# Graph layer plus mixture-of-experts layer on one core: ScalarE empties the count tiles out of PSUM two banks at a time

## The chip, the cores and the metric

One Trainium2 chip, one NeuronCore of it. The metric is the device time of one execution in microseconds; lower is better. Times are quoted in us, durations of single instructions in us or ns as the profile prints them.

## The reference

The input is a graph of 3125 nodes with 256 features each, and 53,125 directed edges sorted by destination. A normalised copy of the features goes through one graph layer, and the result through one mixture-of-experts layer with 16 experts, two per token.

```python
def gnn(feat, W_self, W_neigh, b, src, dst):
    agg = segment_sum(feat[src], dst, num_segments=n)
    deg = segment_sum(ones_like(dst), dst, num_segments=n)
    return feat @ W_self + (agg / maximum(deg, 1.0)[:, None]) @ W_neigh + b

def ffn(x):
    topk_vals, topk_idx = top_k(x @ gate_w + gate_b, 2)
    h = relu(einsum('bsh,ehf->bsef', x, w1) + b1)
    sel = take_along_axis(einsum('bsef,efh->bseh', h, w2) + b2, topk_idx)
    y = x + sum(softmax(topk_vals)[..., None] * sel)
    return layernorm(y) * gamma + beta

x = x + gnn(layernorm(x), ...)
x = x + ffn(layernorm(x), ...)
```

The part that matters here is `agg`: the sum over incoming edges, and the degree.

## The kernel before, in words

The edge sum is done without gathering rows. The 3125 nodes are cut into 25 blocks of 125 (`NB`, `BT`). For a destination block the kernel makes a matrix of edge counts, source node by destination node, and multiplies it with the projected features `HW`; a column of constants in `HW` gives the degree in the same product.

The counts come from one-hot matrices. A group is five destination nodes (`GD`); a block has 25 groups (`BG`). For each group there is one product of two 128-row one-hots (line 1157), which gives a 128 x 125 count tile in PSUM. Four tiles (`QT`) lie side by side in one bank and are called a quad here; a block has seven quads, s = 0 to 6 (`BQ`), the last with a single tile. VectorE makes the one-hots, four tiles at a time in one instruction (`onehots`, line 1472), called a batch here. A block has 25 tiles, so batches and quads run out of step: blocks 4, 8, 12, 16 and 20 begin exactly on a batch, need seven new batches in place of six, and take the seventh for quad 6 alone. Batches live in a ring of five places (`ORING`), of three in the last third.

ScalarE copies each quad from PSUM into an fp16 buffer `AT[j % 2]` in SBUF (`A_evict`, line 898, semaphore `A_out`): seven copies a block, six of 125 x 500 and one of 125 x 125. TensorE then multiplies the 25 slices of `AT` with `HW` (`aggregate`, lines 1206 and 1207, two products a slice).

The gather loop has 25 passes. Pass i builds the count tiles of block i+1 and aggregates block i; TensorE interleaves them: quad 0, a seventh of the aggregation, quad 1, and so on (`build_quad` and `aggregate` in the loop at the end of the list below). Between them it transposes the normalised rows of block i-2 (`turn_xt`, line 1227, after step 2) and multiplies them with the gate (line 1246, at the end of the pass). Every engine runs its own list in the order written; waits are on semaphores, and an engine that waits holds up everything behind it.

In the same loop the expert weights are brought in: 60 pieces, three a pass from pass 1 to 19 and the last three in passes 20 and 21 (`slot_piece`). SP loads a piece, ScalarE writes its high fp16 part (`weight_high`, line 985, semaphore `w_hi`), and VectorE the low part (`weight_low`, line 1565), which waits for the high part. ScalarE's list in a pass is: high part 0, quad 0, normalise the rows of block i-2 (`xt_make`, line 947), quad 1, their high part (`xt_high`, line 970), high part 1, quad 2, copy out the transposed rows (`xtT_out`, line 975), quad 3, squares for the variance of block i-1 (`x1_square`, line 936), high part 2, quads 4, 5 and 6. In passes 12, 17 and 22 two copies for the routing follow at the end (`scale_tokens`, line 955), in passes 13, 18 and 23 five (`scale_blocks`, line 963). VectorE's list is: batches 0 to 2 of the block, the residual rows of block i-1 (`x1_norm`), batch 3, low part 0, batch 4, low part 1, batch 5, low part 2, and batch 6 where there is one; routing steps are sprinkled in. The order of all this is written out by hand; no planner moves it.

PSUM banks 0 to 3 hold quads. Before, quad s of block j goes to bank (7 j + s) % 4, so the ring goes on from block to block, and TensorE may write a quad once the quad four places earlier has been copied out (`pe.wait_ge(A_out, m - 3)`). The aggregation of a block begins when all its quads are out. Block 0 is built earlier, through two other banks.

Of the kernel before, what the change touches and what calls it, by code (L numbers as in the profile page):

```python
# [14 lines left out]
BT = 125  # L15
NB = N // BT
# [3 lines left out]
GD = 5  # L20
NGRP = N // GD
NSEG = 5
BG = BT // GD
QT = 4
PAIR = 2
NQ = NSEG * P // QT
NBATCH = -(-NGRP // QT)
BQ = -(-BG // QT)
ORING = 5
ORING_LATE = 3  # L30
SHRINK_AT = -(-BG * 18 // QT)
# [51 lines left out]
def build(nc, x, src, dst, w_self, w_neigh, gnn_b, gate_w, gate_b, w1, b1, w2, b2, gamma, beta, out):  # L83
    f32, f16, i32, u32 = mybir.dt.float32, mybir.dt.float16, mybir.dt.int32, mybir.dt.uint32
    ALU = mybir.AluOpType
    ACT = mybir.ActivationFunctionType
# [3 lines left out]
    with ctx:  # L90
# [3 lines left out]
        def sem(name):  # L94
            return ctx.enter_context(nc.semaphore(name))
# [114 lines left out]
        AT = [agg_f[:, v * NB * P // 2:(v + 1) * NB * P // 2].bitcast(f16).rearrange("p (h d) -> p h d", d=P) for v in range(2)]  # L210
# [38 lines left out]
        def hot_place(q):  # L249

            return q % ORING if q < SHRINK_AT else (q - SHRINK_AT) % ORING_LATE

# [87 lines left out]
        a = AFTER_GT  # L340
# [30 lines left out]
        PS = ctx.enter_context(nc.psum_tensor("PS", [P, 8, 512], f32))  # L371
        p_A = [PS[:, v, 0:QT * BT] for v in range(4)]
        p_A0 = [PS[:, 6 + v, 0:QT * BT] for v in range(2)]
# [74 lines left out]
        tiles_done = sem("tiles_done")  # L448
        A_out = sem("A_out")
        agg_done = sem("agg_done")  # L450
# [108 lines left out]
        def run_item(job, n, ahead, m):  # L559
# [4 lines left out]
            elif 0 <= k < NITEM:  # L564
                job(k % 4, k // 4)

        def is_last(j):
            return isinstance(j, int) and j == NB - 1

# [15 lines left out]
        def slot_piece(i, r):  # L585

            if i < 1 or i > 21:
                return None
            if i == 20:
                return NPIECE - 3 if r == 0 else None  # L590
            if i == 21:
                return NPIECE - 3 + r if r > 0 else None
            return SLOTS * (i - 1) + r
# [282 lines left out]
        def _(act):  # L876
            a = nc.scalar
# [12 lines left out]
            def A_evict(j, s):  # L890

                if j >= NB:
                    return
                n = min(QT, BG - QT * s)
                act.wait_ge(tiles_done, BG * j + QT * s + n)
                if j >= 2 and s == 0:
                    act.wait_ge(agg_done, j - 1)
                a.activation(AT[j % 2][0:BT, :, QT * GD * s:QT * GD * s + n * GD].rearrange("p h (g l) -> p h g l", l=GD),  # L898
                             (p_A0[s % 2] if j == 0 else p_A[(BQ * j + s) % 4])[0:BT, 0:n * BT].rearrange("p (g h l) -> p h g l", h=NB, l=GD), ACT.Copy).then_inc(A_out, 1)

            for k in range(max(NB + 3, BUILD_AFTER + 2 + BQ)):
                b = k
# [21 lines left out]
                if k == BUILD_AFTER + 2:  # L924
                    act.wait_ge(cleared, 3)
                if 0 <= k - BUILD_AFTER - 2 < BQ:
                    A_evict(0, k - BUILD_AFTER - 2)
# [11 lines left out]
            def xt_make(j):  # L939

                if is_late(j):
                    act.wait_ge(late_scaled, j - NB + 3)
                    act.wait_ge(xtT_made, j)
                    act.wait_ge(xt_lo, j - 1)
                else:
                    act.wait_ge(x1_scaled, j + 1)
                a.activation(xt_of(j), x1_of(j), ACT.Identity, bias=nmr[:, j % 2:j % 2 + 1],
                             scale=rstds[:, j:j + 1]).then_inc(xt_made, 1)
# [17 lines left out]
            def xt_high(j):  # L966

                act.wait_ge(xt_made, j + 1)
                act.wait_ge(xh_stored, DMA * (j + 1))
                a.activation(xh[0:BT, 0, :], xt_of(j), ACT.Copy).then_inc(xt_hi, 1)  # L970
# [6 lines left out]
            def weight_high(n):  # L977

                if n is None:
                    return  # L980
                hi, _, scale, _, stage = weight_piece(n)
                act.wait_ge(w_loaded[n % STAGES], DMA * (n // STAGES + 1))
                if n >= STAGES:
                    act.wait_ge(w_lo, n - STAGES + 1)
                a.activation(hi, stage, ACT.Copy, scale=scale).then_inc(w_hi, 1)  # L985

            act.wait_ge(loop_open, 1)
            for i in range(NB):
                weight_high(slot_piece(i, 0))
                A_evict(i + 1, 0)  # L990
                if i >= 2:
                    xt_make(i - 2)
                A_evict(i + 1, 1)
                if i >= 2:
                    xt_high(i - 2)
                weight_high(slot_piece(i, 1))
                A_evict(i + 1, 2)
                if i >= 2:
                    xtT_out(i - 2)
                A_evict(i + 1, 3)  # L1000
                if 1 <= i < NB - 1:
                    x1_square(i - 1)
                weight_high(slot_piece(i, 2))
                A_evict(i + 1, 4)
                A_evict(i + 1, 5)
                A_evict(i + 1, 6)
                if i in TOKENS_IN:
                    scale_tokens(TOKENS_IN[i])
                if i in BLOCKS_IN:
                    scale_blocks(BLOCKS_IN[i])  # L1010
# [88 lines left out]
        def _(pe):  # L1099
# [38 lines left out]

            def build_quad(j, s):

                m = BQ * j + s
                if j == 0:
                    to = p_A0[s % 2]
                    if s >= 2:
                        pe.wait_ge(A_out, s - 1)
                else:
                    to = p_A[m % 4]
                    pe.wait_ge(A_out, m - 3)
                for g in range(QT * s, min(QT * s + QT, BG)):
                    n = BG * j + g  # L1150
                    q, u = divmod(n, QT)
                    if g == QT * s or u == 0:
                        pe.wait_ge(oh_ready, q + 1)
                    c = g - QT * s
                    r, w = divmod(u, PAIR)
                    hot = oh[hot_place(q)]
                    t.matmul(to[:, c * BT:(c + 1) * BT], hot[:, r, :, w], hot[:, QT // PAIR + r, 0:BT, w],  # L1157
                             start=True, stop=True).then_inc(tiles_done, 1)
# [4 lines left out]
            for b in range(NB):  # L1163
# [11 lines left out]
                if b >= BUILD_AFTER:  # L1175
                    build_quad(0, b - BUILD_AFTER)
            for s in range(NB - BUILD_AFTER, BQ):
                build_quad(0, s)
# [19 lines left out]
            def aggregate(j, s):  # L1198

                if s == 0:  # L1200
                    pe.wait_ge(A_out, BQ * (j + 1))
                    if j >= 2:
                        pe.wait_ge(x1_made, j - 1)
                for h in range(AGG_AT[s], AGG_AT[s + 1]):
                    rows = BT + 1 if h == 0 else BT
                    t.matmul(p_agg[j % 2], AT[j % 2][0:rows, h, :], HW[0:rows, h, D:HS - 1], start=(h == 0), stop=False)  # L1206
                    ins = t.matmul(p_agg[j % 2][:, 0:D], AT[j % 2][0:BT, h, :], HW[0:BT, h, 0:D], start=False, stop=(h == NB - 1))  # L1207
                if s == BQ - 1:
                    ins.then_inc(agg_done, 1)
# [699 lines left out]
```

## Time and profile before

| what | us |
| --- | --- |
| runs: lowest, median, highest | 534.82, 537.28, 540.2 |
| the profiled execution: its span, first to last instruction | 535.5 |
| busy in that span: TensorE, VectorE, ScalarE, GpSimd | 479.3, 420.1, 386.6, 301.8 |
| all 175 copies of quads by ScalarE (line 898), busy | 92.6 |
| granted TensorE clock, mean of the span (1 is 2.4 GHz) | 0.967 |

The profiled execution's own time is not listed apart from the runs; its span is 1.8 us below their median. In the timeline view each row gives the start and the time taken, the engine, the line and operation, and out<-in with its shape; in square brackets, if the engine was idle just before, for how long and what ended that. A row with x3 is three instructions in succession, and its time is that of all of them. The next instruction of an engine usually starts about 0.1 us before the end of the one ahead is recorded.

### The profile page before, as it was taken

What the parts mean: (1) busy time and instruction counts of PE and PEld (TensorE: products, weight loads), DVE (VectorE), ACT (ScalarE), POOL (GpSimd) and SP (SyncE); (2) the same over time, 40 slices, a digit from 0 to 9 for tenths busy, and PEclk for the clock granted to TensorE, in tenths of its full rate; (3) what the DMA queues carried; (4) which work ended last, traced back from release to release, by engine and by line L of the source; (5) the groups of instructions that cost most, each with busy time, mean ns of one, the idle gap of its engine ahead of it and who ended that gap; (6) DMA issues with size and microseconds to landing.
All of it is one profiled execution on the core that took longest, in us unless ns stands there. A gap on an engine that the chain in (4) does not pass through costs nothing.

```text
span 535.5 us, 14555 instructions
## 1 busy us (share of the span) xinstructions
PE 479.3 (89%) x5149; PEld 415.1 (78%) x5149; DVE 420.1 (78%) x1050; ACT 386.6 (72%) x965; POOL 301.8 (56%) x468
## 2 busy tenths in 40 slices
PE   1799989999999999999935899999999999999891
PEld 0455559899888988989834899998998999988671
DVE  4789677888989989989768578887777777765777
ACT  1455648889888988977752788887888888888420
POOL 5684003564545555455302477778877777663485
PEclk9999989999999999999975899999999999999996
DMA  9410022444453444421130233343333233222995
GB/s 214 110 36 1 1 80 80 151 134 135 133 151 115 130 138 124 122 80 37 34 117 16 69 99 104 110 116 109 115 105 111 90 103 106 65 65 69 243 262 157
DMA packets 45403, 56.69 MB, mean 106 GB/s; under 512 B 5672, under 2 KB 38176, under 8 KB 45331
## 3 DMA queue, kind: packets, MB, share of 16 engines
q1 hardware_dynamic: 37842, 39.41, 26.1%
q0 software_dynamic: 6464, 15.46, 9.9%
q10 hardware_dynamic: 1025, 0.89, 0.8%
q8 instruction: 42, 0.69, 0.6%
q14 instruction: 30, 0.25, 0.1%
HBM read 39.73 MB, written 17.99 MB: 108 GB/s over the span
## 4 chain that ended last, share of the span: by engine, by line
PE 59%; DMA 12%; DVE 10%; ACT 9%; issue 6%; POOL 2%; SPq 2%; ACTq 0%; DVEq 0%; POOLq 0%
PE PS L1314 14%; PE PS L1326 13%; PE PS L1206 7%; PE PS L1207 7%; PE PS L1125 6%; PE PS L1157 4%; DMA arena<-xh_tab,tok_of 4%; DMA W<-z_tab 4%; DMA xh_tab<-arena 3%; PE PS L1302 3%; ACT W L985 2%; DVE W L1472 2%; ACT AGG L898 2%; PE PS L1114 2%; DVE W L1565 1%
## 5 line engine op out<-in xcount | busy, mean ns | idle before, releaser
L1206 PE MATMUL PS<-arena,AGG 125*128 125x257 f16 (+1 forms) x625 | 147.5, 274 | 0.0
L1207 PE MATMUL PS<-arena,AGG 125*128 125x256 f16 x625 | 146.8, 272 | 0.0
L898 ACT ACTIVATE AGG<-PS 125x500 f16<-125x500 f32 (+1 forms) x175 | 92.6, 544 | 29.0 <-PE PS L1157 26.5
L1314 PE MATMUL PS<-arena,AGG 128*128 128x128 f16 x1536 | 97.4, 220 | 1.6 <-issue 1.2
L1326 PE MATMUL PS<-AGG,arena 128*128 128x256 f16 x768 | 95.8, 273 | 0.2 <-issue 0.2
L795 POOL DMA_INDIRECT arena<-xh_tab,tok_of x64 | 74.7, 1167 | 37.4 <-DVE tok_of L1746 15.0
L1314 PEld LDWEIGHTS PS<-arena,AGG 128*128 128x128 f16 x1536 | 89.5, 99 | 2.4 <-issue 1.6
L801 POOL DMA_INDIRECT z_tab<-arena,meta_of x64 | 73.3, 1146 | 28.9 <-issue 18.2
L1472 DVE TENSOR_TENSOR W<-table,arena 128x1024 f16<-128x1024 f16 x119 | 81.2, 700 | 2.9 <-PE PS L1157 2.8
L1041 ACT ACTIVATE arena<-PS,arena 128x128 f32<-128x128 f32 x256 | 73.2, 369 | 9.6 <-PE PS L1314 3.4
L1326 PEld LDWEIGHTS PS<-AGG,arena 128*128 128x128 f16 x768 | 72.8, 98 | 8.9 <-issue 0.5
L1817 DVE TENSOR_TENSOR arena<-arena 128x512 f16<-128x512 f32 x64 | 44.3, 692 | 42.6 <-ACT arena L1050 42.2
L1206 PEld LDWEIGHTS PS<-arena,AGG 125*128 125x128 f16 (+1 forms) x625 | 60.7, 97 | 6.9
L1207 PEld LDWEIGHTS PS<-arena,AGG 125*128 125x128 f16 x625 | 60.9, 98 | 5.8
L1157 PE MATMUL PS<-W 128*128 128x125 f16 x473 | 54.0, 222 | 6.0 <-DVE W L1472 3.2
L1565 DVE SCALAR_TENSOR_TENSOR W<-W 128x512 f16<-128x512 f32 x60 | 43.1, 718 | 14.9 <-ACT W L985 14.5
L824 POOL TENSOR_TENSOR arena<-arena 125x256 f16<-125x256 f32 x25 | 20.0, 802 | 57.1 <-ACT arena L970 57.1
L1050 ACT ACTIVATE arena<-arena 128x512 f16<-128x512 f32 x64 | 40.4, 632 | 15.5 <-PE PS L1326 15.4
L1804 DVE COPY AGG<-W 128x2048 f16 x64 | 45.8, 716 | 6.3 <-PE PS L1314 3.9
L1157 PEld LDWEIGHTS PS<-W 128*128 128x128 f16 x473 | 38.1, 100 | 11.0 <-issue 4.1
L1033 ACT ACTIVATE arena<-PS 128x512 f16<-128x512 f16 x64 | 37.8, 590 | 10.7 <-PE PS L1302 10.7
L1810 DVE COPY AGG<-W 128x2048 f16 x64 | 44.8, 700 | 0.0
(265 smaller groups left out, 847.0 us busy)
## 6 DMA issues: line engine op xcount, KB each, us to landing
W<-in_L_ffn_w SPq DMA_DIRECT2D x60, 256.0 KB, 3.1
W<-z_tab SPq DMA_DIRECT2D x5, 896.0 KB
out<-AGG SPq DMA_DIRECT2D x25, 125.0 KB
xh_tab<-arena SPq DMA_DIRECT2D x25, 125.0 KB
out<-W SPq DMA_DIRECT2D x5, 448.0 KB
W<-in_x SPq DMA_DIRECT2D x2, 784.0 KB
AGG<-out SPq DMA_DIRECT2D x6, 224.0 KB
arena<-xh_tab,tok_of POOLq DMA_INDIRECT x64
```

What stands on the lines that cost most here:

```text
L795: g.indirect_dma_start(xsr[:, n % 4, :].bitcast(f16), None, xh_tab[:, :], bass.IndirectOffsetOnAxis(ap=tok_of[:, n:n + 1], axis=0)).then_i ...
L801: g.indirect_dma_start(z_tab[:, :], bass.IndirectOffsetOnAxis(ap=meta_of[:, n:n + 1], axis=0), yo[:, n % 4, :], None, bounds_check=2 * N - ...
L898: a.activation(AT[j % 2][0:BT, :, QT * GD * s:QT * GD * s + n * GD].rearrange("p h (g l) -> p h g l", l=GD), (p_A0[s % 2] if j == 0 else p ...
L1041: ins = a.activation(hr[:, s % 2, c * P:(c + 1) * P], p_h[s % 2][:, c * P:(c + 1) * P], ACT.Relu, bias=b1e[:, s % 2, c:c + 1], scale=1.0 / ...
L1157: t.matmul(to[:, c * BT:(c + 1) * BT], hot[:, r, :, w], hot[:, QT // PAIR + r, 0:BT, w], start=True, stop=True).then_inc(tiles_done, 1)
L1206: t.matmul(p_agg[j % 2], AT[j % 2][0:rows, h, :], HW[0:rows, h, D:HS - 1], start=(h == 0), stop=False)
L1207: ins = t.matmul(p_agg[j % 2][:, 0:D], AT[j % 2][0:BT, h, :], HW[0:BT, h, 0:D], start=False, stop=(h == NB - 1))
L1314: ins = t.matmul(p_h[s % 2][:, c * P:(c + 1) * P], w1e[:, s % 2, wa, k, c * P:(c + 1) * P], xT[:, s % 2, xa, k, :], start=(y == 0), stop=( ...
L1326: ins = t.matmul(p_y[s % 2], h[:, s % 2, c * P:(c + 1) * P], w2e[:, s, wa, c, :], start=(y == 0), stop=(y == len(terms) - 1))
L1472: v.tensor_tensor(oh[hot_place(q)][:, :, :, :], table[:, :, 0:PAIR].unsqueeze(1).to_broadcast([P, rows, P, PAIR]), edges[:, q, :, :].rearr ...
L1565: v.scalar_tensor_tensor(lo, stage, scale, hi, ALU.mult, ALU.subtract).then_inc(w_lo, 1)
L1804: v.tensor_copy(w1e[:, s % 2, :, :, :].rearrange("p a k f -> p (a k f)"), W1[:, bass.ds(e, 1), :, :, :].rearrange("p e a k f -> p (e a k f ...
```

## The change

Blocks 1 to 24 are copied out with four instructions in place of seven: quads 0 and 1, 2 and 3, 4 and 5 in one copy each of 125 x 1000, which reads two neighbouring banks (`A_evict_pair`), and quad 6 alone as before. A pair waits for the last tile of its second quad. To keep the two banks of a pair neighbours, quad s of any block now goes to bank s % 4; what TensorE has to wait for before it writes a bank follows from a small count (`evicted`, `BANK_BEFORE`). A pair stands where the copy of its first quad stood. Block 0 is as it was.

```diff
+EVICTS = -(-BQ // 2)
+BANK_BEFORE = [4, 5, 6, 3]
...
+        def evicted(j, s):
+
+            return s + 1 if j == 0 else BQ + EVICTS * (j - 1) + s // 2 + 1
...
-                             (p_A0[s % 2] if j == 0 else p_A[(BQ * j + s) % 4])[0:BT, 0:n * BT].rearrange("p (g h l) -> p h g l", h=NB, l=GD), ACT.Copy).then_inc(A_out, 1)
+                             (p_A0[s % 2] if j == 0 else p_A[s % 4])[0:BT, 0:n * BT].rearrange("p (g h l) -> p h g l", h=NB, l=GD), ACT.Copy).then_inc(A_out, 1)
+
+            def A_evict_pair(j, s):
+
+                if j >= NB:
+                    return
+                act.wait_ge(tiles_done, BG * j + QT * (s + 2))
+                if j >= 2 and s == 0:
+                    act.wait_ge(agg_done, j - 1)
+                a.activation(AT[j % 2][0:BT, :, QT * GD * s:QT * GD * (s + 2)].rearrange("p h (q g l) -> p q g h l", q=2, l=GD),
+                             PS[0:BT, s % 4:s % 4 + 2, 0:QT * BT].rearrange("p q (g h l) -> p q g h l", h=NB, l=GD), ACT.Copy).then_inc(A_out, 1)
...
                 weight_high(slot_piece(i, 0))
-                A_evict(i + 1, 0)
+                A_evict_pair(i + 1, 0)
                 if i >= 2:
                     xt_make(i - 2)
-                A_evict(i + 1, 1)
                 if i >= 2:
                     xt_high(i - 2)
                 weight_high(slot_piece(i, 1))
-                A_evict(i + 1, 2)
+                A_evict_pair(i + 1, 2)
                 if i >= 2:
                     xtT_out(i - 2)
-                A_evict(i + 1, 3)
                 if 1 <= i < NB - 1:
                     x1_square(i - 1)
                 weight_high(slot_piece(i, 2))
-                A_evict(i + 1, 4)
-                A_evict(i + 1, 5)
+                A_evict_pair(i + 1, 4)
                 A_evict(i + 1, 6)
...
-                m = BQ * j + s
...
-                    to = p_A[m % 4]
-                    pe.wait_ge(A_out, m - 3)
+                    to = p_A[s % 4]
+                    if s >= 4:
+                        pe.wait_ge(A_out, evicted(j, s - 4))
+                    elif j >= 2:
+                        pe.wait_ge(A_out, evicted(j - 1, BANK_BEFORE[s]))
...
-                    pe.wait_ge(A_out, BQ * (j + 1))
+                    pe.wait_ge(A_out, evicted(j, BQ - 1))
```

The lists of TensorE, VectorE, GpSimd and SP keep their order; only ScalarE's list changes. First place: ScalarE's list in pass 3, which builds block 4, before the change. L985 is a high part of a weight piece, L898 a copy of quads out of PSUM, L947 and L970 the normalised rows and their high part, L975 the transposed rows, L936 the squares; `tiles_done` counts finished count tiles.

```order
L985 ACTIVATE W<-W 128x512 [waits w_lo,w_loaded2]
L898 ACTIVATE AGG<-PS 125x25x20 [waits agg_done,tiles_done]
L947 ACTIVATE arena<-AGG,arena,rstds 125x256 [waits x1_scaled]
L898 ACTIVATE AGG<-PS 125x25x20 [waits tiles_done]
L970 ACTIVATE arena<-arena 125x256 [waits xh_stored,xt_made]
L985 ACTIVATE W<-W 128x512 [waits w_lo,w_loaded3]
L898 ACTIVATE AGG<-PS 125x25x20 [waits tiles_done]
L975 ACTIVATE arena<-PS 128x250 [waits xtT_made]
L898 ACTIVATE AGG<-PS 125x25x20 [waits tiles_done]
L936 ACTIVATE arena<-AGG,arena 125x256 [waits xtT_made,xt_lo,x1_scaled,x1_mean]
```

The same stretch in the changed kernel, where L914 is a pair, L904 the single quad, L1001 the high part of a weight piece, L963 and L986 the normalised rows and their high part, L991 the transposed rows and L952 the squares:

```order
L1001 ACTIVATE W<-W 128x512 [waits w_lo,w_loaded2]
L914 ACTIVATE AGG<-PS 125x8x25x5 [waits agg_done,tiles_done]
L963 ACTIVATE arena<-AGG,arena,rstds 125x256 [waits x1_scaled]
L986 ACTIVATE arena<-arena 125x256 [waits xh_stored,xt_made]
L1001 ACTIVATE W<-W 128x512 [waits w_lo,w_loaded3]
L914 ACTIVATE AGG<-PS 125x8x25x5 [waits tiles_done]
L991 ACTIVATE arena<-PS 128x250 [waits xtT_made]
L952 ACTIVATE arena<-AGG,arena 125x256 [waits xtT_made,xt_lo,x1_scaled,x1_mean]
L1001 ACTIVATE W<-W 128x512 [waits w_lo,w_loaded0]
L914 ACTIVATE AGG<-PS 125x8x25x5 [waits tiles_done]
L904 ACTIVATE AGG<-PS 125x25x5 [waits tiles_done]
```

The copy of quads 0 and 1 now stands ahead of the normalised rows, and that of quads 2 and 3 ahead of the transposed rows; both wait for a later tile than the copy that stood there. The copy also walks its elements in another order: before, the innermost run that it writes is 20 elements, now 5, as it was for quad 6.

Second place: ScalarE's list from the end of pass 12 into pass 13, before the change. L955 are the two routing copies.

```order
L985 ACTIVATE W<-W 128x512 [waits w_lo,w_loaded3]
L898 ACTIVATE AGG<-PS 125x25x20 [waits tiles_done] x2
L898 ACTIVATE AGG<-PS 125x25x5 [waits tiles_done]
L955 ACTIVATE AGG<-AGG,tok 125x5x128 [waits rows_hot]
L955 ACTIVATE AGG<-AGG,tok 125x5x128
L985 ACTIVATE W<-W 128x512 [waits w_lo,w_loaded0]
L898 ACTIVATE AGG<-PS 125x25x20 [waits agg_done,tiles_done]
L947 ACTIVATE arena<-AGG,arena,rstds 125x256 [waits x1_scaled]
```

The same stretch in the changed kernel, where L971 are the two routing copies:

```order
L1001 ACTIVATE W<-W 128x512 [waits w_lo,w_loaded3]
L914 ACTIVATE AGG<-PS 125x8x25x5 [waits tiles_done]
L904 ACTIVATE AGG<-PS 125x25x5 [waits tiles_done]
L971 ACTIVATE AGG<-AGG,tok 125x5x128 [waits rows_hot]
L971 ACTIVATE AGG<-AGG,tok 125x5x128
L1001 ACTIVATE W<-W 128x512 [waits w_lo,w_loaded0]
L914 ACTIVATE AGG<-PS 125x8x25x5 [waits agg_done,tiles_done]
L963 ACTIVATE arena<-AGG,arena,rstds 125x256 [waits x1_scaled]
```

Behind the routing copies the normalised rows of pass 13 stand behind a pair that waits for quad 1, not behind a copy that waits for quad 0.

## Rows read from the trace of the kernel before

**Rows 1.** Busy time by stage: the stretch of the passes that bring in weights.
```profile
core 0: us, PE busy (x) PEld busy (x) DVE busy (x) ACT busy (x) POOL busy (x), PEclk, DMA share, GB/s
89.10:232.10 143.00, 138.25 (x1472) 124.50 (x1471) 127.81 (x298) 124.86 (x285) 77.03 (x164) 1.00 0.43 130
```
**Rows 2.** Waits of TensorE for one-hots: us in total, times, longest.
```profile
PE PS L1157 <- DVE W L1472: 3.2, 5, 1.2
...
PE PS L1157 <- DVE oh_extra L1472: 1.4, 3, 0.9
```
**Rows 3.** Waits of VectorE for high parts, and of ScalarE for count tiles.
```profile
DVE W L1565 <- ACT W L985: 14.5, 19, 1.4
...
ACT AGG L898 <- PE PS L1157: 26.5, 40, 2.2
```
**Rows 4.** Timeline, TensorE: count tiles at passes 3 to 7 (first row block 4).
```profile
96.65 0.39 PE L1157 MATMUL PS<-oh_extra 128*128 128x125 f16 x4
...
97.75 0.40 PE L1157 MATMUL PS<-W 128*128 128x125 f16 x4
...
100.20 0.39 PE L1157 MATMUL PS<-W 128*128 128x125 f16 x4
...
103.73 0.22 PE L1157 MATMUL PS<-W 128*128 128x125 f16 x1 [0.48 <-DVE W L1472]
...
112.32 0.39 PE L1157 MATMUL PS<-W 128*128 128x125 f16 x4
...
119.84 0.27 PE L1157 MATMUL PS<-W 128*128 128x125 f16 x2
...
127.36 0.34 PE L1157 MATMUL PS<-oh_extra 128*128 128x125 f16 x3
```
**Rows 5.** Timeline, ScalarE: pass 3.
```profile
100.40 0.38 ACT L975 ACTIVATE arena<-PS 128x250 f32<-128x250 f32 x1
100.67 0.58 ACT L898 ACTIVATE AGG<-PS 125x500 f16<-125x500 f32 x1
101.14 0.51 ACT L936 ACTIVATE arena<-AGG,arena 125x256 f32<-125x256 f32 x1
...
101.63 0.63 ACT L985 ACTIVATE W<-W 128x512 f16<-128x512 f32 x1
```
**Rows 6.** Timeline, VectorE: low part and one-hots of passes 3, 5 and 6.
```profile
102.29 0.69 DVE L1565 SCALAR_TENSOR_TENSOR W<-W 128x512 f16<-128x512 f32 x1 [0.93 <-ACT W L985]
102.90 1.28 DVE L1472 TENSOR_TENSOR W<-table,arena 128x1024 f16<-128x1024 f16 x2
...
118.57 0.68 DVE L1472 TENSOR_TENSOR W<-table,arena 128x1024 f16<-128x1024 f16 x1
...
126.09 0.69 DVE L1472 TENSOR_TENSOR oh_extra<-table,arena 128x1024 f16<-128x1024 f16 x1
```
**Rows 7.** Groups of ScalarE's instructions by shape: busy us, mean ns of one, idle before.
```profile
L898 ACT ACTIVATE AGG<-PS 125x500 f16<-125x500 f32 x150 | 85.9, 586 | 22.1 <-PE PS L1157 21.6
...
L955 ACT ACTIVATE AGG<-AGG,tok 125x640 f16<-125x640 f16 x10 | 9.5, 1021 | 4.6 <-DVE AGG L1655 4.6
...
L898 ACT ACTIVATE AGG<-PS 125x125 f16<-125x125 f32 x25 | 7.3, 291 | 6.9 <-PE PS L1157 4.9
...
L1077 ACT ACTIVATE AGG<-PS 96x1000 f16<-96x1000 f16 x3 | 2.8, 999 | 0.1
```
**Rows 8.** Timeline, TensorE: the start of block 12.
```profile
158.94 0.39 PE L1157 MATMUL PS<-oh_extra 128*128 128x125 f16 x4 [0.25 <-DVE oh_extra L1472]
```
**Rows 9.** Timeline, ScalarE: routing copies at the end of pass 12, and pass 13.
```profile
174.72 1.90 ACT L955 ACTIVATE AGG<-AGG,tok 125x640 f16<-125x640 f16 x2
176.49 0.60 ACT L985 ACTIVATE W<-W 128x512 f16<-128x512 f32 x1
```
**Rows 10.** Busy time by stage: the stretch around the first routing copies.
```profile
168.00:190.00 22.00, 21.93 (x236) 19.84 (x235) 19.58 (x55) 21.24 (x50) 10.60 (x23) 1.00 0.41 126
```
**Rows 11.** Timeline, TensorE: the transposes in pass 5.
```profile
115.66 0.38 PE L1227 MATMUL PS<-ident,arena 125*128 125x125 f32 x2
```

## The prediction

> **What bounds the kernel now.** I read the slices of the page first: the change touches only the gather loop, and there TensorE is busy in nine tenths of nearly every slice at the full granted clock. Then busy time by stage: in the 143 us in which weights are brought in, TensorE is busy 138.25, VectorE 127.81, ScalarE 124.86 [rows 1]. TensorE bounds the loop, at a granted clock of 1.00, so at 2.4 GHz. The other two have only a tenth of slack, and TensorE reads what both make.
>
> Then the waits. Inside the loop TensorE loses time to one-hots: 4.6 us in eight waits [rows 2]. Why are one-hots late, when VectorE has slack? The answer is one line lower: VectorE stands 14.5 us, 19 times, before a low part of a weight piece, waiting for ScalarE's high part [rows 3], and the next one-hots are queued behind it. ScalarE in its turn stands 26.5 us before copies of quads, waiting for TensorE's tiles [rows 3], with the high parts queued behind those. So there is a ring: TensorE's tiles, ScalarE's copy, ScalarE's high part, VectorE's low part, VectorE's one-hots, TensorE's tiles.
>
> Last the timeline, to see the ring once round in pass 3, which builds block 4. Quad 3 ends at 100.20 + 0.39 = 100.59 [rows 4]. ScalarE starts its copy at 100.67, the squares at 101.14, high part 2 at 101.63, which ends at 102.26 [rows 5]. VectorE starts low part 2 at 102.29 after 0.93 us of waiting, and the seventh batch at 102.90 [rows 6]; a batch takes 0.68, so it ends at 103.58. TensorE's quad 6 starts at 103.73 after 0.48 us idle [rows 4]: 0.15 us from the end of a batch to the tile. An ordinary pass takes 119.84 - 112.32 = 7.52 us [rows 4].
>
> **The change, part by part.**
>
> *What a pair costs.* No pair is in this trace. From 125 to 500 elements a copy grows from 291 to 586 ns [rows 7], 0.79 ns an element, so 1000 elements come to about 0.98 us. A copy of 1000 elements out of PSUM elsewhere takes 0.999 [rows 7]. The pair writes in runs of five elements; quad 6 does so already and its 291 ns fit the same line. From far away: 640 strided elements cost 1021 ns [rows 7], 1.6 ns an element, which would make a pair 1.6 us. I take 1.00, the nearest row, with 0.98 and 1.6 as ends; a gain below 0.98 I exclude, as the number of elements is unchanged. The next instruction starts about 0.1 before the recorded end, so a pair takes 0.90 of the queue, and a single copy 0.47 (100.67 to 101.14) [rows 5].
>
> *What is saved.* Three times a pass 2 x 0.47 - 0.90 = about 0.04 to 0.1 us of ScalarE's time. It lands where ScalarE waits for tiles anyhow (the 26.5 us [rows 3]) and moves no end. I count nothing for it.
>
> *What comes later.* Before, quad 3's copy ran as soon as its tiles were there, and quad 2 and the transposed rows were already out. Now both quads go out together when quad 3 is ready, and the transposed rows (step 0.27, 100.40 to 100.67 [rows 5]) stand behind them. From quad 3's end to high part 2 there were 0.47 + 0.49; now 0.90 + 0.27 + 0.49. High part 2 comes 0.90 + 0.27 - 0.47 = 0.70 us later. High part 1 moves too: quad 1 ends 97.75 + 0.40 - 96.65 = 1.50 us into the pass [rows 4], and the pair, the normalised rows and their high part follow it. VectorE has 0.93 us of idle before low part 2, and that is used up; but it cannot start ahead of the high part, so the one-hots behind it are 0.70 later. Who waits for them?
>
> *Term A: quad 6 of blocks 4, 8, 12, 16 and 20.* Its batch stands directly behind low part 2, and TensorE waits for it already (the first of the five is 103.73 [rows 4]). No slack is left: 5 x 0.70 = 3.5 us.
>
> *Term B: the first tiles of a block.* Block 8's first batch ends at 126.09 + 0.69 = 126.78, its tile starts at 127.36 [rows 4, 6]: 0.58, less the 0.15 that the tile needs, 0.43 of slack, and 0.70 - 0.43 = 0.27 us are lost. Block 7 starts its second tile on the new batch, 0.06 later: 119.90 - (118.57 + 0.68) - 0.15 = 0.50, so 0.20 lost [rows 4, 6]. I take 0.2 for eight blocks of this kind (3, 4, 6, 7, 8, 10, 11, 14): 1.6 us. Block 12 waits at its start already [rows 8]: the full 0.70. Blocks 5, 9 and 13 follow a quad 6 that already waited and lose nothing more. Together 2.3.
>
> *Term C: passes with routing copies.* ScalarE's idle time in a pass now lies in one place, before the pair of quads 0 and 1: with the chain above it would end high part 0 some 0.35 us into the next pass and wait until 1.50. The two routing copies take 176.49 - 174.72 = 1.77 [rows 9], 0.6 more than that. The normalised rows then end some 3.6 us into the pass, and TensorE's transpose, 115.66 - 112.32 = 3.34 into it [rows 4, 11], waits 0.35. Before, they stood behind a single copy of quad 0. Two such sets of two passes lie among the weights: 4 x 0.35 = 1.4. A wait here shortens the next one for one-hots, so I count half, 0.7; ends 0 and 2.8.
>
> *Banks.* TensorE gets two waits in new places. The first tiles of a block wait for the pair of quads 4 and 5 of the block before, the aggregation for quad 6. In pass 3 the chain is: pair at 100.67, transposed rows 101.57, squares 101.84, high part 2 at 102.33, pair 102.85 to 103.85, quad 6 to about 104.05. Undisturbed, the next pass starts at 96.65 + 7.52 = 104.17. The cover is thin, 0.1 to 0.3 us, but it holds; where the one-hots delay the pass it is wider. Cost nothing; if the cover is gone, 0.2 a pass, some 4 us.
>
> *Sum.* 3.5 + 2.3 + 0.7 = 6.5 us. It is made against an execution of 535.5 us span; the runs' median lies 1.8 above that span, and I put the sum on the median: 537.3 + 6.5 = 543.8. With a pair of 1.6 the shift is 1.3: A 6.5, B 8 x 0.8 + 1.3 = 7.7, C 2.8, together 17, or 554.
>
> *A rule against the trace.* The Trainium skill (Perfetto Trace Analysis, section Optimizing Scalar/DVE Operations) says that grouping into larger operations helps if the engine is saturated, and that where ScalarE or VectorE aren't saturated but cause bubbles elsewhere, breaking up instructions may let work finish sooner. By its first half the change would gain what the saved time gives (the second rival below); by its second half it loses. ScalarE's idle time before the copies puts this kernel in the second half, except around the routing copies.
>
> **The rivals.**
>
> *Only the waits that exist already grow, and only in part.* The later one-hots meet slack that I don't see, as one-hots are made up to five batches ahead. For it: outside the eight waits nothing is late now [rows 2]. Against it: the slack at the start of blocks 7 and 8 is read from rows, and it is smaller than the shift. Term A alone: 537.3 + 3.5 = 540.8.
>
> *ScalarE is the bound after all, and the change relieves it: faster.* Around the first routing copies ScalarE is busy 21.24 of 22.00 us [rows 10]. If the saved time brought high parts forward, the waits for one-hots would shrink, by 4.6 us at most [rows 2]: 532.7. It decides from the point where high part 2 comes earlier than now, that is where ScalarE is so far behind that quad 3 is done before its turn. In pass 3 ScalarE starts quad 3's copy 0.08 after its tiles, so it isn't behind there.
>
> *The pair is slow or the banks come free too late: ScalarE becomes the bound.* If strided writes cost what the routing copies pay, or the thin cover of the banks fails, each pass pays. 537.3 + 6.5 + 4 = 547.8 to 554. For it: the 1021 ns row; against it: quad 6's 291 ns.
>
> **How the numbers follow.** The forecast has a chance of 0.55, the first rival 0.27, the faster one 0.06, the last 0.12. One per cent, 5.4 us, is about what a measurement of this kernel can tell from no change. The forecast lies just beyond it; about a quarter of its chance falls within. Faster by over 1% would need more than all waits for one-hots: 0.04. Within 1%: the first rival, what is left of the second and the forecast's share, 0.42. Slower by over 1%: 0.54. The range from 538 to 551 takes in the first rival, the forecast with C at either end, and the failed cover; it leaves out the faster case and the slowest pair.
>
> **What would show it.** Right: three pairs a pass at about 1.0 us; ScalarE idle once a pass, before the first pair; high part 2 about 0.7 later after quad 3's end; TensorE idle about 1.2 us before quad 6 of block 4 in place of 0.48, and 0.2 to 0.3 before the first tiles of blocks 6 to 8; waits of TensorE for one-hots of some 10 us in place of 4.6; nothing changed before and after the loop. Wrong: TensorE's waits for one-hots not longer, a pair far from 1.0 us, or TensorE waiting for banks (`A_out`) every pass.

## The result, and the profile after

The changed kernel takes 550.14 us (median of 4 runs, 549.04 to 550.4) where the kernel before takes 537.10 beside it (the median of its four runs; the 537.28 ahead of the prediction is the upper of the two in the middle): a ratio of 1.0237, 95% interval 1.0203 to 1.0272. That is 13 us slower; 6.5 were forecast, with 551 as the upper end of the range. The profiled execution has a span of 548.3 us, 12.8 more than the one of before.

Busy time by stage places the loss. The stretch of the passes that bring in weights took 143 us [rows 1] and takes 155 now. TensorE's busy time in it grew by 4 us, ScalarE's by 8, although ScalarE has three instructions fewer in each pass.

```profile
core 0: us, PE busy (x) PEld busy (x) DVE busy (x) ACT busy (x) POOL busy (x), PEclk, DMA share, GB/s
89.00:244.00 155.00, 142.57 (x1471) 124.16 (x1470) 125.05 (x298) 132.94 (x230) 75.24 (x164) 1.00 0.39 119
```

The groups of ScalarE's instructions by shape say why ScalarE is busier. A pair takes 1.294 us. It had been priced at 1.00 from [rows 7].

```profile
L914 ACT ACTIVATE AGG<-PS 125x1000 f16<-125x1000 f32 x72 | 93.2, 1294 | 30.5 <-PE PS L1172 30.4
```

TensorE's waits in the loop, which were 4.6 us for one-hots [rows 2], are put down by the profile to one-hots with 7.2 us (the first and the last row), to copies of quads with 4.0 (L904 and L914), and to the normalised rows, which the transposes read, with 5.2 (L963).

```profile
PE PS L1172 <- DVE W L1487: 5.6, 4, 1.5
PE PS L1242 <- ACT arena L963: 5.2, 4, 3.9
...
PE PS L1172 <- ACT AGG L904: 2.2, 5, 0.4
PE PS L1172 <- ACT AGG L914: 1.8, 9, 0.2
...
PE PS L1172 <- DVE oh_extra L1487: 1.6, 2, 1.4
```

Two of these rows need care. Of the 5.2 us before transposes, 3.9 are one wait after the loop that the kernel before has too; three waits in the loop are new. Of the 2.2 us put down to L904, the copy of quad 6, one wait stands in block 0, in both kernels. The other four, 1.7 us, stand before the first tiles of blocks 4, 8, 16 and 20, which in the code wait for the pair of quads 4 and 5 and for a batch, not for quad 6. Here are ScalarE's last two copies of block 3 and the batch for block 4:

```profile
94.89 1.29 ACT L914 ACTIVATE AGG<-PS 125x1000 f16<-125x1000 f32 x1
...
96.06 0.28 ACT L904 ACTIVATE AGG<-PS 125x125 f16<-125x125 f32 x1
```
```profile
95.64 0.69 DVE L1487 TENSOR_TENSOR oh_extra<-table,arena 128x1024 f16<-128x1024 f16 x1
```

The bank was free at 96.18 and the batch ended at 96.33. The tile starts at 96.47 (next fences), about 0.15 us after the batch, the same delay as before quad 6. So these four are waits for one-hots: 8.9 us in the loop for one-hots, and 1.8 us, the row of L914, in nine waits for a bank.

VectorE's waits for high parts went from 14.5 us in 19 waits [rows 3] to 31.5 in 35:

```profile
DVE W L1580 <- ACT W L1001: 31.5, 35, 1.4
```

The same pass as before, the one that builds block 4, in the timeline: TensorE's first tiles of block 4, quad 3, quad 6 and the start of block 5; then ScalarE from the pair of quads 2 and 3 to high part 2 (L1001); then VectorE's low part 2 (L1580) and the batches behind it.

```profile
96.47 0.39 PE L1172 MATMUL PS<-oh_extra 128*128 128x125 f16 x4 [0.43 <-ACT AGG L904]
...
100.11 0.39 PE L1172 MATMUL PS<-W 128*128 128x125 f16 x4
...
104.67 0.22 PE L1172 MATMUL PS<-W 128*128 128x125 f16 x1 [1.38 <-DVE W L1487]
...
105.74 0.39 PE L1172 MATMUL PS<-W 128*128 128x125 f16 x4
```
```profile
100.66 1.29 ACT L914 ACTIVATE AGG<-PS 125x1000 f16<-125x1000 f32 x1
101.83 0.36 ACT L991 ACTIVATE arena<-PS 128x250 f32<-128x250 f32 x1
102.08 0.51 ACT L952 ACTIVATE arena<-AGG,arena 125x256 f32<-125x256 f32 x1
...
102.57 0.63 ACT L1001 ACTIVATE W<-W 128x512 f16<-128x512 f32 x1
```
```profile
103.23 0.69 DVE L1580 SCALAR_TENSOR_TENSOR W<-W 128x512 f16<-128x512 f32 x1 [1.13 <-ACT W L1001]
103.84 2.49 DVE L1487 TENSOR_TENSOR W<-table,arena 128x1024 f16<-128x1024 f16 x4
```

From the end of quad 3 (100.11 + 0.39 = 100.50) to the start of high part 2 are 2.07 us; before they were 101.63 - 100.59 = 1.04 [rows 4, 5]. So high part 2 comes 1.03 us later, and TensorE stands 1.38 us before quad 6 where it stood 0.48 [rows 4]. The pass takes 9.27 us, from 96.47 to 105.74, where it took 8.16 (table below).

An ordinary pass shows a second ring. Here is ScalarE in the pass that builds block 6, from its one wait, for quad 1, to the pair of quads 4 and 5, and TensorE's first tiles of blocks 6 and 7.

```profile
115.30 1.30 ACT L914 ACTIVATE AGG<-PS 125x1000 f16<-125x1000 f32 x1 [0.98 <-PE PS L1172]
116.48 0.59 ACT L963 ACTIVATE arena<-AGG,arena,rstds 125x256 f32<-125x256 f32 x1
117.10 0.42 ACT L986 ACTIVATE arena<-arena 125x256 f16<-125x256 f32 x1
117.42 0.61 ACT L1001 ACTIVATE W<-W 128x512 f16<-128x512 f32 x1
117.94 1.28 ACT L914 ACTIVATE AGG<-PS 125x1000 f16<-125x1000 f32 x1
...
120.37 1.28 ACT L914 ACTIVATE AGG<-PS 125x1000 f16<-125x1000 f32 x1
```
```profile
113.71 0.44 PE L1172 MATMUL PS<-W 128*128 128x125 f16 x4 [0.19 <-ACT AGG L914]
114.87 0.39 PE L1172 MATMUL PS<-W 128*128 128x125 f16 x4
...
121.71 0.49 PE L1172 MATMUL PS<-W 128*128 128x125 f16 x4 [0.20 <-ACT AGG L914]
```

ScalarE runs without a gap from 115.30 to 121.65, where the pair of quads 4 and 5 ends; TensorE's next block starts at 121.71, because its first two banks are free then. The list is 6.4 us long, and quad 1 ends 1.55 us after the block's start (114.87 + 0.39 - 113.71): 8.0 us a pass, where TensorE's own work takes 7.52 [rows 4].

### The profile page after: what moved, and what is told of

It reads as the page before. It is cut to its first block, busy times and chain, and to the rows that moved or that the text cites. A ratio compares the mean times of both kernels' runs of the same rounds, so it can differ in the third digit from the quotient of the medians.

```text
span 548.3 us, 14480 instructions
## 1 busy us (share of the span) xinstructions
PE 483.3 (88%) x5149; PEld 413.2 (75%) x5149; DVE 416.9 (76%) x1050; ACT 397.1 (72%) x893; POOL 301.2 (55%) x468
## 4 chain that ended last, share of the span: by engine, by line
PE 57%; ACT 14%; DVE 8%; DMA 7%; issue 7%; POOL 5%; ACTq 0%; SPq 0%; DVEq 0%; POOLq 0%
PE PS L1329 13%; PE PS L1341 12%; PE PS L1221 7%; PE PS L1222 7%; PE PS L1172 5%; ACT AGG L914 5%; DMA arena<-xh_tab,tok_of 4%; PE PS L1138 4%; PE PS L1317 2%; ACT W L1001 2%; DMA W<-z_tab 1%; ACT arena L963 1%; DMA W<-in_dst 1%; PE PS L1127 1%; ACT AGG L971 1%
## 5 line engine op out<-in xcount | busy, mean ns | idle before, releaser
L914 ACT ACTIVATE AGG<-PS 125x1000 f16<-125x1000 f32 x72 | 93.2, 1294 | 30.5 <-PE PS L1172 30.4
L801 POOL DMA_INDIRECT arena<-xh_tab,tok_of x64 | 73.3, 1145 | 37.4 <-DVE tok_of L1761 14.9
L807 POOL DMA_INDIRECT z_tab<-arena,meta_of x64 | 74.6, 1166 | 29.4 <-issue 19.6
L1487 DVE TENSOR_TENSOR W<-table,arena 128x1024 f16<-128x1024 f16 x119 | 79.3, 686 | 1.4 <-PE PS L1172 1.3
L1580 DVE SCALAR_TENSOR_TENSOR W<-W 128x512 f16<-128x512 f32 x60 | 41.6, 694 | 31.6 <-ACT W L1001 31.5
L830 POOL TENSOR_TENSOR arena<-arena 125x256 f16<-125x256 f32 x25 | 16.1, 643 | 68.1 <-ACT arena L986 68.1
L1172 PEld LDWEIGHTS PS<-W 128*128 128x128 f16 x473 | 36.9, 98 | 16.4 <-ACT AGG L914 9.6
```

The source lines that it names most:

```text
L801: g.indirect_dma_start(xsr[:, n % 4, :].bitcast(f16), None, xh_tab[:, :], bass.IndirectOffsetOnAxis(ap=tok_of[:, n:n + 1], axis=0)).then_i ...
L807: g.indirect_dma_start(z_tab[:, :], bass.IndirectOffsetOnAxis(ap=meta_of[:, n:n + 1], axis=0), yo[:, n % 4, :], None, bounds_check=2 * N - ...
L914: a.activation(AT[j % 2][0:BT, :, QT * GD * s:QT * GD * (s + 2)].rearrange("p h (q g l) -> p q g h l", q=2, l=GD), PS[0:BT, s % 4:s % 4 + ...
L1487: v.tensor_tensor(oh[hot_place(q)][:, :, :, :], table[:, :, 0:PAIR].unsqueeze(1).to_broadcast([P, rows, P, PAIR]), edges[:, q, :, :].rearr ...
```

## The experiments

All times are medians; the ratio is against the kernel before on the same chip, whose median was 537.10 us beside the change, 536.23 beside the first four experiments and 535.83 beside the other four.

| kernel | us | ratio, 95% interval | a pair | passes of blocks 4, 5, 6, 7, 8 | blocks 2 to 24 |
| --- | --- | --- | --- | --- | --- |
| before | 537.10 to 535.83 | 1 | | 8.16, 7.52, 7.52, 7.53, 8.23 | 172.9 |
| the change | 550.14 | 1.0237, 1.0203 to 1.0272 | 1294 ns | 9.27, 7.97, 8.01, 8.29, 9.27 | 186.2 |
| pair of quads 4 and 5 alone | 538.83 | 1.0045, 1.0020 to 1.0071 | 1308 ns | 8.20, 7.53, 7.52, 7.53, 8.48 | 174.7 |
| pairs of quads 0 to 3 alone | 548.64 | 1.0245, 1.0216 to 1.0274 | 1297 ns | 9.27, 7.61, 8.01, 8.63, 9.27 | 185.3 |
| two copies per pair | 541.08 | 1.0100, 1.0066 to 1.0134 | 2 x 589 ns | 8.86, 7.52, 7.58, 8.34, 8.87 | 178.8 |
| before, element order alone | 541.75 | 1.0096, 1.0065 to 1.0127 | | 8.62, 7.52, 7.52, 7.53, 8.68 | 176.0 |
| pair in runs of 40 | 542.37 | 1.0117, 1.0053 to 1.0181 | 1001 ns | 8.81, 7.52, 7.52, 8.28, 8.80 | 177.7 |
| the change, high part 2 first | 546.73 | 1.0197, 1.0137 to 1.0258 | 1297 ns | 8.43, 7.97, 8.13, 8.35, 8.49 | 181.1 |
| before, high part 2 first | 534.10 | 0.9956, 0.9921 to 0.9991 | | 7.52, 7.53, 7.52, 7.53, 7.61 | 169.8 |
| runs of 40 and high part 2 first | 534.75 | 0.9968, 0.9938 to 0.9999 | 996 ns | 8.27, 7.52, 7.52, 7.53, 8.06 | 170.8 |

The passes are the us from a block's first count tile to the next block's, in the profiled execution; the last column is from block 2's first tile to block 24's.

**One-hots or banks: pairs at one end only.** First the pair of quads 4 and 5 alone, then the pairs of quads 0 to 3 alone.

```diff
-                A_evict_pair(i + 1, 0)
+                A_evict(i + 1, 0)
                 if i >= 2:
                     xt_make(i - 2)
+                A_evict(i + 1, 1)
...
-                A_evict_pair(i + 1, 2)
+                A_evict(i + 1, 2)
                 if i >= 2:
                     xtT_out(i - 2)
+                A_evict(i + 1, 3)
```

> The changed kernel with quads 4 and 5 alone copied as a pair; quads 0 to 3 are copied singly, at the places of the kernel before, and the banks are those of the changed kernel. Theory of the one-hots (the loss comes from ScalarE's high part 2 of a weight piece being written later after quad 3, and from the one-hots queued behind it): high part 2 is as early as before, so 537 us, within 2 us. Theory of the banks (the loss comes from the next block's first quad waiting for the pair of quads 4 and 5): most of the 13 us stays, 543 us or more, and TensorE waits for the pair at the start of a block.

538.83 us, 0.45% above before. The theory of the banks expected 543 or more, and it falls in that form: a pair of quads 4 and 5 costs little where nothing ahead of it is late. Only one wait of TensorE is put down to a pair:

```profile
136.38 0.22 PE L1176 MATMUL PS<-W 128*128 128x125 f16 x1 [0.80 <-ACT AGG L916]
```

That is quad 6 of block 8, whose bank was freed by the copy of quad 2 3.2 us before, while its batch ended 0.15 us before; so it is again a wait for the seventh batch. Of the 1.8 us by which the loop grew, 0.8 lie behind the routing copies: the passes of blocks 14 and 19 take 7.90 and 8.13 us against 7.51 and 7.69. This kernel also has the new order of banks, so that order by itself accounts for no more than these 0.45%.

```diff
-                A_evict_pair(i + 1, 4)
+                A_evict(i + 1, 4)
+                A_evict(i + 1, 5)
```

> The changed kernel with quads 4 and 5 copied singly; quads 0 and 1, and 2 and 3, stay pairs. Theory of the one-hots: high part 2 is as late as in the changed kernel, 546 to 550 us. Theory of the banks: the copies of quads 4 and 5 free their banks one by one, and most of the loss goes, 541 us or less.

548.64 us, a ratio of 1.0245: all of the loss is there without the pair of quads 4 and 5. Before count tiles TensorE waits for one-hots alone now, 11.0 us of it, and none of its waits for a copy of quads grew:

```profile
PE PS L1175 <- DVE W L1490: 7.4, 11, 1.5
...
PE PS L1175 <- DVE oh_extra L1490: 3.6, 8, 1.2
```

**Price or place.** The pair's place and wait, but two copies of 500 in the old element order.

```diff
-                a.activation(AT[...].rearrange("p h (q g l) -> p q g h l", q=2, l=GD), PS[0:BT, s % 4:s % 4 + 2, ...], ACT.Copy).then_inc(A_out, 1)
+                for c in range(s, s + 2):
+                    ins = a.activation(AT[...].rearrange("p h (g l) -> p h g l", l=GD), p_A[c % 4][...], ACT.Copy)
+                ins.then_inc(A_out, 1)
```

> The changed kernel with each pair written as two copies of 500 elements, in the element order of the kernel before, at the pair's place and behind the pair's wait. Theory of the price (the pair's 1.29 us in place of 1.00 makes about half of the loss): two copies take 0.94 of the queue where the pair takes 1.17, high part 2 comes about 0.75 later than before instead of 1.0, and the time is 543 to 545 us, the sum that was forecast. Theory of the place alone (waiting for the second quad does it, whatever the copy costs): 548 to 550 us.

541.08 us, 5.4 above before by the ratio; two of the 0.47 steps are 0.94. The expectation was 543 to 545, so its direction held and its size was somewhat high. With the price gone more than half of the loss goes; the place alone costs 1.0%.

**What makes the pair dear.** The kernel before, with the element order of the pair in its single copies.

```diff
-                ....rearrange("p h (g l) -> p h g l", l=GD), ....rearrange("p (g h l) -> p h g l", h=NB, l=GD), ACT.Copy)
+                ....rearrange("p h (g l) -> p g h l", l=GD), ....rearrange("p (g h l) -> p g h l", h=NB, l=GD), ACT.Copy)
```

> The kernel before, single copies and all, with only the order of elements in a copy changed: runs of five as in the pair, not of twenty. If the order of elements makes the pair dear (1.1 ns an element in place of 0.79), a copy of 500 goes from 586 to 680 ns or more, and the time to 538 to 541 us. If the second bank or the length does it, the copy stays at 586 ns, within 15, and the time at 537 us.

A copy of 500 elements takes 737 ns where it took 586 [rows 7], and quad 6, which has one group and so the same order either way, stays at 288:

```profile
L898 ACT ACTIVATE AGG<-PS 125x500 f16<-125x500 f32 x150 | 107.1, 737 | 18.2 <-PE PS L1157 17.7
...
L898 ACT ACTIVATE AGG<-PS 125x125 f16<-125x125 f32 x25 | 7.2, 288 | 3.6 <-PE PS L1157 3.6
```

The order makes the copy dear, not the second bank. It costs the kernel before 0.96% by itself, 541.75 us, a little over the expected 541.

Then the pair with its elements walked node by node, so that it writes runs of 40. For that the four tiles of a bank lie 128 columns apart, and the eight tiles of a pair at one stride.

```diff
-                    t.matmul(to[:, c * BT:(c + 1) * BT], ...)
+                    t.matmul(to[:, c * P:c * P + BT], ...)
...
-                ....rearrange("p h (q g l) -> p q g h l", q=2, l=GD), ...
+                ....rearrange("p h (g l) -> p h g l", l=GD), ...
```

> The changed kernel with the four tiles of a bank laid 128 columns apart in place of 125, so that a pair can be walked node by node and writes runs of 40 elements in place of 5; places and waits of the copies are those of the changed kernel. Theory of the element order (runs of five make the pair dear, as in the run with the order alone): a pair takes 0.98 to 1.02 us, high part 2 comes 0.70 later than before, 541 to 543 us, like the run with two copies. Rival (the length or the second bank makes it dear): the pair stays near 1.29 us and the time at 548 to 550.

The pair takes 1001 ns, as expected, and the time is 542.37 us:

```profile
L914 ACT ACTIVATE AGG<-PS 125x1000 f16<-125x1000 f32 x72 | 72.0, 1001 | 38.3 <-PE PS L1172 38.2
```

This copy reads runs of five out of PSUM and the pair of the change reads whole banks in sequence; so it is the writing in short pieces that costs. The Trainium skill (Advanced Engine Details and Errata, section Memory Cachelines) says that SBUF serves successive accesses at full rate as long as they stay in one 16-byte line, and that an access to another line pays. Five fp16 elements are 10 bytes, and the next run lies 256 bytes on; the 151 ns more for 100 runs in place of 25 agree with the rule in direction.

**Two rings.** High part 2 ahead of the pair of quads 2 and 3, in the changed kernel.

```diff
                 weight_high(slot_piece(i, 1))
+                weight_high(slot_piece(i, 2))
                 A_evict_pair(i + 1, 2)
...
-                weight_high(slot_piece(i, 2))
                 A_evict_pair(i + 1, 4)
```

> The changed kernel with high part 2 moved from behind the squares to ahead of the pair of quads 2 and 3; nothing else. Theory of the one-hots alone: high part 2 no longer waits for quad 3, and the loss goes, 537 us or less. Theory of two rings of nearly equal length: the one-hot waits go (the blocks 4, 8, 12, 16 and 20 lose nothing more), but ScalarE's own list from quad 1 to the pair of quads 4 and 5 is still 6.4 us long, so that the ordinary passes still take 7.9 to 8.0 us with TensorE waiting for the banks: 542 to 546.

546.73 us, just above the range of the theory of two rings. Its pattern is there: one-hots are gone from TensorE's waits but for one of 1.5 us before quad 6 of block 12, the passes of blocks 4 and 8 fell from 9.27 to 8.43 and 8.49, and the ordinary ones stay at 7.97 to 8.35 with fourteen waits for the banks of a pair. What the theory had left out is the first row, the transposes, which wait nine times for the normalised rows (one of 3.9 us, after the loop, is there in every kernel):

```profile
PE PS L1242 <- ACT arena L963: 6.6, 9, 3.9
...
PE PS L1172 <- ACT AGG L914: 2.9, 14, 0.2
```

**A version that beats both.** The same move in the kernel before.

```diff
                 weight_high(slot_piece(i, 1))
+                weight_high(slot_piece(i, 2))
                 A_evict(i + 1, 2)
...
-                weight_high(slot_piece(i, 2))
                 A_evict(i + 1, 4)
```

> The kernel before, single copies, with only high part 2 moved from behind the squares to ahead of quad 2. Theory of the one-hots: VectorE's waits for high parts before low part 2 go, quad 6 of blocks 4, 8, 12, 16 and 20 waits less, and the time falls by 2 to 4.6 us, to 532 to 534.5. Rival (VectorE itself, not ScalarE, sets when the one-hots come): no change, 535 to 537.

534.10 us, 0.44% below before; 1.7 us by the medians, just under what was expected, and 2.4 by the ratio, its small end. The pass of block 4 is an ordinary one now. In it VectorE's low part 2 no longer waits, and quad 6 starts without a gap:

```profile
101.61 0.68 DVE L1565 SCALAR_TENSOR_TENSOR W<-W 128x512 f16<-128x512 f32 x1
102.21 2.48 DVE L1472 TENSOR_TENSOR W<-table,arena 128x1024 f16<-128x1024 f16 x4
```
```profile
103.83 0.22 PE L1157 MATMUL PS<-W 128*128 128x125 f16 x1
...
104.91 0.28 PE L1157 MATMUL PS<-W 128*128 128x125 f16 x2
```

VectorE's waits for high parts did not go, though: they are 13.2 us in 18 waits, where they were 14.5 in 19 [rows 3]. What fell is TensorE's five waits before quad 6, from 3.9 us together to 1.7, of which block 12 has 1.5.

Last, both repairs on the changed kernel: pairs in runs of 40, and high part 2 first.

> Both together on the changed kernel: pairs written in runs of 40 and high part 2 ahead of the pair of quads 2 and 3. Theory of two rings: ScalarE's list is 0.8 us shorter than the pass needs, so no waits for banks, and the one-hots come as early as in the kernel before with high part 2 moved; 532 to 535 us. Theory that any pair costs time by waiting for its second quad: 539 us or more.

534.75 us. By the times, pairs cost nothing that can be told once they are cheap and the urgent instruction stands ahead of them; they gain nothing over single copies either. In the profile the passes of blocks 4 and 8 are still 8.27 and 8.06 us, longer than with single copies.

## Why the prediction was right in its direction and short in its size

**What bounds the loop: right.** TensorE bounds it, and it loses time by waiting for one-hots that stand behind low parts, which stand behind high parts, which stand behind copies. Moving high part 2 alone, in two kernels, removed most of the waits before quad 6: 7.0 us fell to 2.1 in the changed kernel, 3.9 to 1.7 in the kernel before.

**What a pair costs: wrong, and this is the step that failed.** The prediction drew a line through 291 and 586 ns and said that quad 6, which writes in runs of five already, fits it. The line mixed two patterns: the copy of 125 writes runs of five, that of 500 runs of twenty. With runs of five a copy of 500 takes 737, and from there to 1294 for 1000 are 1.11 ns an element, not 0.79. The stated ends, 0.98 and 1.6 us, held the value; the choice of the nearest row did not.

**The shift of high part 2: mis-sized by that.** 0.70 was the forecast, 1.03 was measured in pass 3. A pair takes 1.17 of the queue in place of 0.90. With pairs of 1.00 us (runs of 40) the shift in that pass is 0.65.

**Where the loop lost time.** From block 2's first tile to block 24's, TensorE runs the same 1795 instructions in both kernels, so the steps from each start to the next can be laid side by side. They add up to 13.4 us more: 3.1 before quad 6, 6.0 before and in the first quads of blocks, 3.5 before and in the transposes and 0.9 before the gate products; the rest comes to -0.2.

**Term A: near its size by luck.** TensorE's waits before quad 6 of blocks 4, 8, 12, 16 and 20 were 0.48, 0.55, 1.22, 0.66 and 0.95 us and are 1.38, 1.32, 1.51, 1.41 and 1.37. That is 3.1 more, where 3.5 were forecast. But with the shift as measured, the same working gives 5 x 1.03 = 5.2. It took the shift of pass 3 for all five passes. Before the change high part 2 started 1.04, 1.11, 1.20, 1.22 and 1.76 us after quad 3's end in these five; after it, 1.96 in that of block 16 and 2.06 to 2.08 in the others. So the later passes had less to lose. With pairs of 1.00 us, the price that was assumed, the five waits grew by 1.8 us and not by 3.5. Too small a shift and too full a count made up for each other.

**Term B: far too small, and in part another wait.** It gave 2.3 us, for one-hots; the first quads lost 6.0. The 0.2 to 0.3 that the prediction expected before the first tiles of blocks 6 and 7 are there, as 0.19 and 0.20, but they are waits for a bank. Block 7's first tile starts at 121.71; its batch was there 2.3 us before:

```profile
118.70 0.68 DVE L1487 TENSOR_TENSOR W<-table,arena 128x1024 f16<-128x1024 f16 x1
```

Nine blocks start so (3, 6, 7, 10, 14, 15, 18, 19 and 23), and each loses 0.34 to 0.36 us there, 3.1 together. The waits for one-hots grew elsewhere: blocks 4, 8, 16 and 20 now stand 0.42 to 0.43 us at their start, and block 12, for which the full 0.70 was counted, stands 0.25 as it did before. Ordinary passes, as those of blocks 5, 6, 9 and 10, were forecast to lose 0.2 us at most and lose 0.44 to 0.49: with pairs of 1.29 us ScalarE's own list became a second ring, nearly as long as that of the one-hots. The prediction had this as its last rival, the banks that come free too late, at a chance of 0.12. The two rings don't add up: without late banks the loss stays (pairs of quads 0 to 3 alone, 1.0245), and without late one-hots before quad 6 most of it stays (high part 2 first, 1.0197). A cheaper pair shortens both.

**Term C: seen, and larger than counted.** In the four passes behind routing copies, those that build blocks 14, 15, 19 and 20, the transposes came 0.69, 0.42, 0.62 and 0.27 us later, 2.0 together; 0.7 was counted, with 2.8 as the end. In the first of them:

```profile
185.37 0.60 ACT L963 ACTIVATE arena<-AGG,arena,rstds 125x256 f32<-125x256 f32 x1
```
```profile
186.02 0.43 PE L1242 MATMUL PS<-ident,arena 125*128 125x125 f32 x2 [0.53 <-ACT arena L963]
```

The normalised rows end at 185.97, 4.0 us into a pass that began at 181.96, where 3.6 were forecast. In the other passes the transposes lost a further 1.5 us, for which the sum had no term. With pairs of 1.00 us almost nothing of this is left: 0.3 us over all passes.

**What no term held.** 0.9 us lie before the gate product in the pass that builds block 11; most of it is a wait for VectorE's routing steps (0.7 us).

**The sum at the assumed price: right as a total, not term by term.** The kernel with pairs of 1.00 us is 1.17% slower (0.53 to 1.81), the one with two copies 1.00% (0.66 to 1.34). 6.5 us are 1.2%; the first of the two intervals, 2.8 to 9.7 us, holds the first rival's 3.5 as well. In their profiles the stretch from block 2 to block 24 grew by 4.8 and 5.9 us. In the first, quad 6 has 1.8 of it for 3.5 forecast, the first quads 1.4 for 2.3, the transposes 0.3 for 0.7, and 1.2 lie where the sum had nothing. So the mechanism carries the larger part of the size; the rest of the agreement is chance. The other half of the 13 us is the price of short runs.

**The range and the signs.** The measured 550.14 lies inside 538 to 551, but next to its end, which was there for a failed cover of the banks; it also lies in the span of the last rival, 547.8 to 554. Two of the three signs that were named for being wrong came: a pair far from 1.0 us, and waits for banks, at nine block starts though not in every pass.

**The other rivals.** The waits that exist already growing alone, 540.8, is too little. ScalarE was not relieved: its busy time in the weight passes rose. Of the rule that the prediction quotes from the Trainium skill (Perfetto Trace Analysis, section Optimizing Scalar/DVE Operations), the half on breaking up instructions agrees with the runs in direction: pairs that cost no more than two single copies, in the pair's place, are 1.17% slower than single copies.

## What to carry to other kernels

Before merging two copies, look at what stands behind them in the engine's list: a merged copy waits for the later of its two inputs, and everything behind it waits too, so work that others wait for goes ahead of it. Price a merged copy from a row with the same runs on the side it writes, not only with the same number of elements. When a saving lands on an engine that waits anyway, moving one urgent instruction forward can be worth more than removing three.

## What the runs showed that was not expected

Writing fp16 in runs of five cost 151 ns more for 500 elements (737 against 586), and 293 ns more for 1000 (1294 against 1001 in runs of 40); reading runs of five out of PSUM shows no such cost: the 1001 ns, which read so, stand beside 999 for a copy of 1000 elements that reads runs of 125 (L1077 [rows 7]).

The granted clock differed early in the loop. From 74 to 82 us, behind a stretch in which TensorE was busy for 9.37 of 12 us in both, it was 0.82 before and 1.00 after:

```profile
74.00:82.00 8.00, 8.00 (x73) 6.82 (x72) 5.08 (x8) 3.83 (x8) 0.00 (x0) 0.82 0.44 133
```
```profile
74.00:82.00 8.00, 8.00 (x85) 6.98 (x85) 5.91 (x12) 4.56 (x5) 0.32 (x1) 1.00 0.44 133
```

Before, it was 0.50, the level of 1.2 GHz, from 74 to 76 us, and 1.00, that of 2.4, from 77 us on. The pass of block 1, about the same stretch, took 7.21 us in the changed kernel and 8.44 before, 1.2 us given back. In the experiments the stretch had 0.65 to 0.87 in seven of the eight profiles, and block 1 took 9.97 us at 0.65 and 8.22 at 0.87; in the one with the pairs of quads 0 to 3 alone it had 1.00 and block 1 took 7.05. What decides it stays open.
